# Half of the second layer's message sums moved into its edge stage, and the edge tables moved into the first node stage

**Trace summary.** How to read it: one execution, slowest core, us unless ns; L and a number is a source line. 1 busy time by engine, 2 the same in 40 slices (tenths; PEclk the granted TensorE clock), 3 DMA queues, 4 the chain that set the end, 5 groups by cost and what they waited for, 6 DMA issues and landing times. The chain is left out here.

```text
span 5893.3 us, 107135 instructions
## 1 busy us (share of the span) xinstructions
PE 4031.9 (68%) x30886; PEld 2466.3 (42%) x30886; DVE 3626.1 (62%) x10103; ACT 775.4 (13%) x2216; POOL 3560.2 (60%) x3384
## 2 busy tenths in 40 slices
PE   7278877787788876874444444445444557789999
PEld 4144444444444443643443343444443457623333
DVE  6377767777667775545555555555555533378886
ACT  1011111111111111531111111111111100000000
POOL 0377777777777775007777777777777710044444
PEclk9999999999999998657777777777777789999999
DMA  4355565555655555445555556555555579876764
GB/s 170 107 181 179 181 191 181 182 180 182 188 180 182 180 180 157 162 139 181 179 179 179 178 175 181 180 182 178 179 179 177 178 315 423 352 242 219 225 218 157
DMA packets 501558, 1143.27 MB, mean 194 GB/s; under 512 B 109898, under 2 KB 298396, under 8 KB 475662
## 3 DMA queue, kind: packets, MB, share of 16 engines
q1 hardware_dynamic: 279174, 816.10, 41.0%
q0 software_dynamic: 158672, 282.68, 16.4%
q10 hardware_dynamic: 63618, 43.23, 2.5%
HBM read 764.92 MB, written 376.76 MB: 194 GB/s over the span
## 5 line engine op out<-in xcount | busy, mean ns | idle before, releaser
L1091 POOL DMA_INDIRECT m_table<-e_ms,e_rows x1616 | 1614.4, 999 | 512.0 <-issue 458.7
L523 POOL DMA_INDIRECT e_g<-h_table,e_src x1616 | 1577.1, 976 | 497.8 <-issue 477.1
L99 DVE TENSOR_TENSOR e_pr<-e_pW,e_g 128x128 f32<-128x128 f32 (+1 forms) x4848 | 1043.0, 293 | 591.1 <-DMA e_g<-h_table,e_src 464.5
L1137 PE MATMUL e_pR<-e_bin,e_rest 128*128 128x200 bf16 x808 | 244.3, 302 | 1058.3 <-DVE e_hit L1182 1056.6
L602 PE MATMUL e_pW<-e_fc,e_hid 128*128 128x448 f32 x1616 | 754.0, 594 | 0.0
L1147 PE MATMUL e_pM<-e_yw,e_oh 128*128 128x160 f32 x3232 | 686.7, 368 | 10.7 <-DVE e_oh L1189 10.7
L1147 PEld LDWEIGHTS e_pM<-e_yw,e_oh 128*128 128x128 f32 x3232 | 594.3, 241 | 13.7 <-issue 11.0
L1137 PEld LDWEIGHTS e_pR<-e_bin,e_rest 128*128 128x128 bf16 x808 | 84.5, 105 | 1230.1 <-DVE e_hit L1182 1228.1
L1505 POOL TENSOR_TENSOR u_z<-u_rep,u_a 128x1344 f32<-128x1344 f32 x112 | 342.4, 3057 | 372.4 <-DVE u_z L1529 372.4
L615 PE MATMUL e_pS<-e_pr,e_st 128*32 128x160 f32 x12928 | 541.4, 307 | 22.2 <-DVE e_pr L99 22.1
L615 PEld LDWEIGHTS e_pS<-e_pr,e_st 128*32 128x32 f32 x12928 | 380.8, 112 | 348.1 <-issue 230.3
(11 more groups left out here) (183 smaller groups left out, 5129.2 us busy)
## 6 DMA issues: line engine op xcount, KB each, us to landing
m_table<-e_zero SPq DMA_DIRECT2D x100, 1529.5 KB
n_mb<-m_table SPq DMA_DIRECT2D x98, 1529.5 KB
e_rel<-rel_row SPq DMA_DIRECT2D x202, 512.0 KB
e_attr<-in_attr_row SPq DMA_DIRECT2D x202, 500.0 KB
u_rep<-x_table SPq DMA_DIRECT2D x112, 672.0 KB
e_es<-in_es SPq DMA_DIRECT2D x202, 256.0 KB
u_rep<-x_table SPq DMA_DIRECT2D x112, 448.0 KB
t_table<-e_w ACTq DMA_DIRECT2D x404, 80.0 KB
```

The source lines that it names most:

```text
L99: mult = lambda o, a, b: nc.vector.tensor_tensor(o, a, b, ALU.mult)
L523: nc.gpsimd.indirect_dma_start(G[:, 2 * k + g, t, :], None, scratch["H0"], bass.IndirectOffsetOnAxis(ap=src[:, k, tile:tile + 1], axis=0)) ...
L1091: nc.gpsimd.indirect_dma_start(scratch["M"], bass.IndirectOffsetOnAxis(ap=rows[:, j, t:t + 1], axis=0), MS[:, j, t, :], None).then_inc(sen ...
L1137: nc.tensor.matmul(both_tiles, rest[:, :], pair(g, half), start=False, stop=True, skip_group_check=True)
```

**Timings so far.**

| | before |
|---|---|
| median of 3 runs | 5887.79 us (5885.04 to 5924.36) |
| profiled execution, its own time | 5895.09 us |
| its span | 5893.3 us |
| busy PE / DVE / ACT / POOL | 4031.9 / 3626.1 / 775.4 / 3560.2 us |
| mean DMA rate | 194 GB/s |

**Reference program.**

```python
h = relu(layernorm(x))
x = x + L0_gnn(h, node_vec1, src, dst, edge_attr_4, edge_attr_64, ...)
h = relu(layernorm(x))
# second layer: row = src, col = dst
m0, m1 = _tp(xj0, xj1, e0, e1, ...)      # xj = h[col], e from edge_attr_4
d0, d1 = _lin(xj0, xj1, lm0, lm1)
msgs = merge(m0 + d0, m1 + d1)
agg = segment_sum(msgs, row, num_segments=N)
return h + update(h, agg)
```

**Change tried.** The table of messages gets two parts of 100 buckets with 10 x 128 places each. Loop steps 0 to 50 of the second edge stage write to part 0, steps 51 to 100 to part 1. While the steps of part 1 run, ScalarE issues loads of part 0, two buckets to a step, VectorE makes their one-hot matrices, and TensorE sums them; the sums stay in SBUF (`PART`). The sum stage reads part 1 alone and adds `PART` on VectorE. In the second edge stage the attributes come in two transfers (80 and 45 partitions, one of 125 before), and ScalarE copies each group's attributes to PSUM, from where VectorE reads them. The stage `windows` is gone: its loads and its VectorE work stand in the first node stage, `rdst` is loaded and `rel_row` stored in 96 + 5 partitions where one transfer had 101, and `X` of the first stage is kept as residual, so the middle stage no longer loads it.

```diff
-CAPACITY = 19 * P
+CAPACITY = 10 * P
+PARTS = 2
+PLACES = PARTS * BUCKETS * CAPACITY
+RUN = CAPACITY // P
+CUT = 51
...
 # input_nodes: loads
+            sp.dma_start(dst[:, :, :], io["dst_lane"].rearrange("p (g t) -> p g t", t=GT)).then_inc(dst_in, 16)
+            sp.dma_start(base[:, :], io["dst_first"].to_broadcast([P, GROUPS])).then_inc(dst_in, 16)
+            for a0, a1 in ((0, 96), (96, 101)):
+                sp.dma_start(rdst[a0:a1, :, :], io["dst_row"].rearrange("(a b) (c e) -> a (b c) e", b=2, c=2)[a0:a1, :, :]).then_inc(dst_in, 16)
...
-                weave([(tile, i, 0, True), (norm_step, i + 1, 0, more)])
+                weave([(tile, i, 0, True), (norm_step, i + 1, 0, more), (lambda i, u: window(u), i, 0, isinstance(i, int) and i == 0),
+                       (lambda i, u: sources(u), i, 0, isinstance(i, int) and i == 1)])
...
 # second_by_window
-                sp.dma_start(attr[0:5 * REACH, k, :, :].rearrange("p g e -> p (g e)"),
-                             io["attr_row"][bass.ds(h, 1), :, :].to_broadcast([REACH, 5, HT * P])).then_inc(attr_in[k], 16)
+                for first, count in ((0, 16), (16, REACH - 16)):
+                    sp.dma_start(attr[5 * first:5 * (first + count), k, :, :].rearrange("p g e -> p (g e)"),
+                                 io["attr_row"][bass.ds(h, 1), :, :].to_broadcast([count, 5, HT * P])).then_inc(attr_in[k], 16)
...
+            def part(n, k, j):
+
+                if j == 3:
+                    act.wait_ge(s_done, n + 1)
+                    nc.scalar.activation(PART[:, bass.ds(n, 1), :].rearrange("p o d -> p (o d)"), pS[:, :], ACT.Copy).then_inc(part_ready, 1)
+
+            def load(n, k):
+
+                if isinstance(n, int) and n == 0:
+                    for j in range(RING):
+                        act.wait_ge(sent[j], 16 * GT * CUT)
+                for b in range(2):
+                    act.dma_start(MB[:, k, b, :, :].rearrange("p q d -> p (q d)"),
+                                  runs[bass.ds(2 * n + b, 1), :, :].rearrange("o p d -> (o p) d")).then_inc(m_in[k][b], 16)
+
+            def attributes(q, i, k, g):
+                if g == 0:
+                    act.wait_ge(attr_in[k], 32 * (i + 1))
+                wait_from(act, oh_ready, q - 1)
+                nc.scalar.activation(pA[g][:, :], attr[:, k, g, :], ACT.Copy).then_inc(a_done, 1)
...
+            def sums(n, k, j):
+
+                if j < 3:
+                    return
+                pe.wait_ge(sel_ready, 2 * n + 2)
+                wait_from(pe, part_ready, n)
+                for r in range(RUN):
+                    for b in range(2):
+                        last = nc.tensor.matmul(pS[HALF * b:HALF * b + HALF, :], SEL[:, b, r, :], MB[:, k, b, r, 0:D],
+                                                start=(r == 0), stop=(r == RUN - 1), skip_group_check=True)
+                last.then_inc(s_done, 1)
...
+            def selects(n, k, j):
+
+                if j < 2:
+                    return
+                b = j - 2
+                wait_from(dve, s_done, n)
+                dve.wait_ge(m_in[k][b], 16 * (n // 2 + 1) if isinstance(n, int) else 8 * (n - k) + 16)
+                nc.vector.tensor_tensor(SEL[:, b, :, :], MB[:, k, b, :, D:MW].to_broadcast([P, RUN, HALF]),
+                                        lanes[:, :].unsqueeze(1).to_broadcast([P, RUN, HALF]), ALU.is_equal).then_inc(sel_ready, 1)
...
-                nc.vector.scalar_tensor_tensor(OH[:, g, :], rel[:, k, g, :], node[:, :], attr[:, k, g, :], ALU.is_equal,
+                nc.vector.scalar_tensor_tensor(OH[:, g, :], rel[:, k, g, :], node[:, :], pA[g][:, :], ALU.is_equal,
                                                ALU.mult).then_inc(oh_ready, 1)
...
 # sums_transposed
-        runs = scratch["M"][0:BUCKETS * CAPACITY, :].rearrange("(b p q) d -> b p (q d)", p=P, q=RUN)
+        runs = scratch["M"][BUCKETS * CAPACITY:PLACES, :].rearrange("(b p q) d -> b p (q d)", p=P, q=RUN)
...
+                nc.vector.tensor_tensor(A[:, n % 2, :], pS[n % 2][:, :], PART[:, n, :], ALU.add).then_inc(a_ready, 1)
```

More of the change, by code:

```diff
@@ L181, in input_nodes @@
         zero = sb("n1_zero", [P, 4 * TROW])
+        dst = sb("w_dst", [P, GROUPS, GT], I32)
+        base = sb("w_base", [P, GROUPS], I32)
+        src = sb("w_src", [P, GROUPS * GT], I32)
+        number = sb("w_number", [P, GROUPS * GT], I32)
+        spare = sb("w_spare", [P, 1])
+        low = sb("w_low", [P, GROUPS, GT])
+        high = sb("w_high", [P, GROUPS, GT])
+        up = sb("w_up", [P, GROUPS])
+        good = sb("w_good", [P, 1])
+        rising = sb("w_rising", [P, 1])
+        ones = sb("w_ones", [P, P])
+        rdst = sb("w_rdst", [101, GT, GT * P], I32)
+        rrel = sb("w_rrel", [101, GT, GT * P])
+        pB = ctx.enter_context(nc.psum_tensor("w_pB", [P, 1], FP32))
+        dst_in, rel_out, attr_in = sem("w_dst_in"), sem("w_rel_out"), sem("w_attr_in")
+        links, first_set = sem("w_links"), sem("w_first_set")
+        src_in, spare_set, split, slots_ready = sem("w_src_in"), sem("w_spare_set"), sem("w_split"), sem("w_slots_ready")
+        rel_ready, rrel_ready, delta_ready = sem("w_rel_ready"), sem("w_rrel_ready"), sem("w_delta_ready")
+        good_ready, bad_ready, bad_set = sem("w_good_ready"), sem("w_bad_ready"), sem("w_bad_set")
         pT = [ctx.enter_context(nc.psum_tensor(f"n1_pT{k}", [P, 2, P], FP32)) for k in range(2)]
@@ L205, in _ @@
                 sp.dma_start(wv[V * k:V * k + V, 96 + V * k:96 + V * k + V], io["sc_wv"]).then_inc(w_in, 16)
+            sp.dma_start(X[:, NSUB:TILES, :], x[:, NSUB:TILES, :]).then_inc(x_in, 16)
+            sp.dma_start(src[:, :], io["src_lane"]).then_inc(src_in, 16)
+            sp.dma_start(attr[:, :, :].rearrange("p t c -> p (t c)"), io["attr_lane"]).then_inc(attr_in, 16)
+            sp.wait_ge(rrel_ready, 1)
+            for a0, a1 in ((0, 96), (96, 101)):
+                sp.dma_start(scratch["rel_row"].rearrange("(a b) e -> a (b e)", b=2)[a0:a1, :],
+                             rrel[a0:a1, :, :].rearrange("a g e -> a (g e)")).then_inc(rel_out, 16)
             def rows(i):
@@ L211, in _ @@
             iterate(sp, NIT, rows)
+            sp.wait_ge(rel_out, 32)
+            sp.wait_ge(attr_in, 16)
             sp.wait_ge(h0_out, 16 * NIT)
@@ L329, in body, with window @@
             def body(i, more=True):
-                weave([(tile, i, 0, True), (norm_step, i + 1, 0, more)])
+                weave([(tile, i, 0, True), (norm_step, i + 1, 0, more), (lambda i, u: window(u), i, 0, isinstance(i, int) and i == 0),
+                       (lambda i, u: sources(u), i, 0, isinstance(i, int) and i == 1)])
+            def window(u):
+                if u == 0:
+                    starts = base[:, :].unsqueeze(2).to_broadcast([P, GROUPS, GT])
+                    dve.wait_ge(dst_in, 64)
+                    nc.vector.memset(ones[:, :], 1.0)
+                    nc.vector.tensor_tensor(rel[:, :, :], dst[:, :, :], starts, ALU.subtract).then_inc(rel_ready, 1)
+                elif u == 1:
+                    nc.vector.tensor_tensor(rrel[:, :, :], rdst[:, :, :], rdst[:, :, 0:1].to_broadcast([101, GT, GT * P]),
+                                            ALU.subtract).then_inc(rrel_ready, 1)
+                    nc.vector.memset(delta[:, 0:1], 0.0).then_inc(first_set, 1)
+                    nc.vector.tensor_tensor(delta[:, 1:GROUPS], base[:, 1:GROUPS], base[:, 0:GROUPS - 1],
+                                            ALU.subtract).then_inc(delta_ready, 1)
+                elif u == 2:
+                    dve.wait_ge(first_set, 1)
+                    dve.wait_ge(delta_ready, 1)
+                    nc.vector.tensor_scalar(up[:, :], delta[:, :], 0.0, None, ALU.is_ge).then_inc(links, 1)
+                    dve.wait_ge(links, 1)
+                    nc.vector.tensor_reduce(rising[:, :], up[:, :], AX.X, ALU.add).then_inc(links, 1)
+                    dve.wait_ge(rel_ready, 1)
+                    nc.vector.tensor_scalar(low[:, :, :], rel[:, :, :], 0.0, None, ALU.is_ge).then_inc(links, 1)
+                elif u == 3:
+                    nc.vector.tensor_scalar(high[:, :, :], rel[:, :, :], float(REACH - 1), None, ALU.is_le).then_inc(links, 1)
+                elif u == 4:
+                    dve.wait_ge(links, 4)
+                    nc.vector.tensor_tensor(low[:, :, :], low[:, :, :], high[:, :, :], ALU.mult).then_inc(links, 1)
+                    dve.wait_ge(links, 5)
+                    nc.vector.tensor_scalar(high[:, :, :], dst[:, :, :], float(NPAD), None, ALU.is_ge).then_inc(links, 1)
+                elif u == 5:
+                    dve.wait_ge(links, 6)
+                    nc.vector.tensor_tensor(low[:, :, :], low[:, :, :], high[:, :, :], ALU.max).then_inc(links, 1)
+                else:
+                    dve.wait_ge(links, 7)
+                    nc.vector.tensor_reduce(good[:, :], low[:, :, :], AX.XY, ALU.add).then_inc(links, 1)
+                    dve.wait_ge(links, 8)
```

(130 more changed lines are left out.)

46 lines of the change are left out of this document (21 added, 25 removed).

**Predicted.** It took the sum stage as bound by loads, the first node stage by dependences and the second edge stage by GpSimd: 5888 - 170 - 60 = 5658 us, with the second edge stage at 0; predicted 5655, range 5560 to 5750.

**Outcome.** The edit saved 3.3% of the run time.

| | before | after |
|---|---|---|
| median, runs beside each other | 5904.95 us (4 runs) | 5711.6 us (4 runs, 5678.64 to 5740.27) |
| ratio after to before | | 0.9671, 95% interval 0.9603 to 0.9739 |
| profiled span | 5893.3 us | 5716.2 us |

The account below looks back on a forecast made before the run.

Parts of the forecast that it names:

- Message sums: Sum stage, bound by loads at 422 GB/s: 80.8 MB read in place of 153.5, 170 us off.
- Edge tables: Before the first edge stage: 86 us of exposed work move into the first node stage, adding 25; 60 us off.
- Second edge stage: Stage paced by GpSimd, taking on part 0's loads and sums: 0 net, between 50 us gained and 90 lost.
- may give a little back: Second edge stage: attributes in two transfers and read from PSUM might gain a little time; no separate size given.
- The arithmetic fits beside: Second edge stage: part 0's one-hot matrices and sums fit, with TensorE busy half the time and VectorE 57 per cent.
- The path to a slower kernel: Second edge stage, second half: loads delay landings, 1.5 us for each of 202 groups, 303 us, giving 5961; slower had chance 0.03.

**Why the prediction was right on the whole and wrong in one term.**

The forecast was 5655 us, between 5560 and 5750; the kernel took 5711.6, and 5904.95 before beside it: 193 us gained where the sum had 230. The two profiled executions differ by 177.1 us, and the parts below add up to that. The largest of them that went against the forecast is the second edge stage: 36.4 us that the sum had at 0.

- **Message sums, 170 us off for reading 10 of 19 places with full DMA engines: right.** The main cause of the faster kernel is that the sum stage reads 805 KB a bucket in place of 1529.5 with the DMA engines full in both cases; it went from 410.7 to 244.1 us, 166.6 less. In the three kernels that read 1529.5 KB it took 410.7 to 416.6 us, in the five that read 805 it took 244.1 to 256.4, so the changed kernel's 244.1 is at the low end.
- **Edge tables, 60 us off (86 removed, 25 added to the first node stage): right, a little low.** 67.5 us came off, and with this part alone the kernel took 5833.24 us, 0.9887 of before. The first node stage took 13.9 us more, not 25, and 81.4 of the 95.3 us behind it went. Some 50 us of that stretch had been one engine moving 26 GB/s for a load and a store of 101 partitions.
- **Second edge stage, 0 net: this is the term that failed.** It cost 36.4 us in the profiles, which the margin stated for it (50 gained to 90 lost) held. Two effects lie in it, one on each side: the gain had been called small and the loss was expected from another wait.
- *The gain was undersized.* Attributes read from PSUM "may give a little back": with that part alone the stage took 2065.7 us in place of 2107.2, as each of 1616 scatters took 974 ns in place of 999. In the changed kernel with attributes read from SBUF, its transfers still split, the first half of the stage ran at 1.307 us a scatter as before, and with the copy to PSUM at 1.276. The page "SBUF — State Buffer" of the Trainium skill (section "SBUF: two separate sides") states that a VectorE instruction with two SBUF inputs and a GpSimd one that reads SBUF hold a shared pair of ports exclusively. The 25 ns agree with that; no run here shows the ports themselves.
- *The loss was put on the wrong wait.* The forecast was that loads would hold up the landings of scatters, for which ScalarE's buffers wait. These waits vanished (875.4 us in the second half before, 17.4 after). What came late was the attribute transfer, 213.8 us of waiting, and through ScalarE's copy the one-hot, the places and GpSimd, which starved 65.6 us. With the loads cut to a tenth GpSimd starved 4.0 us and the half ran at 1.296 us a scatter in place of 1.379; with all loads, but attributes read straight from SBUF, it starved 4.8 us. So it takes both: the traffic of the loads, and ScalarE in the chain, where it also stands behind the sums and issues the loads. That the traffic acts through late attributes is what the waits say (213.8 us fell to 22.4 with a tenth of the loads), but no run had them early with all loads in place; and with one of the two loads issued earlier in the step GpSimd's wait fell to 36.6 us while the wait for attributes stayed at 224.2.
- **The arithmetic fits beside: right, at a small price.** The page's group of scatters has GpSimd's busy time in them and its idle time ahead of them:

| kernel | stage, us | in scatters, us | idle before them, us |
|---|---|---|---|
| before | 2107.2 | 1614.4 | 512.0 |
| before, with the attribute part alone | 2065.7 | 1574.1 | 508.4 |
| changed | 2143.6 | 1590.2 | 570.4 |
| changed, a tenth of the loads | 2077.3 | 1586.1 | 508.4 |

Beside the attribute part alone, the changed kernel's stage is 77.9 us longer: 62.0 us of idle time and 16.1 us of longer scatters. With a tenth of the loads the idle time is back at 508.4, with all of TensorE's and VectorE's added work in place, so that work starves nobody. The scatters stay 12.0 us longer; which instruction does that was not tried.
- **Not in the sum:** the middle stage, 15.5 us longer in the profile, and the first edge stage, 5.0 longer. In five kernels whose code is the same up to the end of the middle stage, that stage took 319.1 to 352.9 us, so no run shows that the 15.5 belong to the change. The first edge stage took 2069.8 to 2078.1 us in these five and 2068.5 to 2069.4 in the three with the old table; the changed kernel zeroes 100 pieces of 1610 KB there in place of 1529.5, and whether that is the cause was not tried.
- **The path to a slower kernel** (1.5 us more for each of 202 groups, 303 us) did not come about: the second half has 200 groups (50 steps of four), and each took 0.31 us more than before (4 x 0.078).

**What to carry to other kernels.**

Work whose limit is a full DMA queue is worth moving into a stage paced by another engine, and nearly all of it comes off; but look at which of that stage's small transfers has the least time to land, and keep engines that can stop out of the chain behind it. An extra copy that frees the pacing engine can be a gain on its own and a link too many once something else is added: measure the parts apart, since 41.5 us of gain (2107.2 to 2065.7) and 77.9 of loss (2065.7 to 2143.6) stood here as one number. A transfer of 101 partitions showed as 6.2 per cent of 16 engines in the DMA rows: a share that stays at a sixteenth is worth a look.

**What the runs showed of the hardware that was not expected.**

The middle stage, whose work is the same in all eight kernels but for one early load of the input, took 303.5 to 352.9 us, in the order of TensorE's granted clock: 303.5 at 0.63, 319.1 and 323.2 at 0.59, 334.1 at 0.56, 342.5 at 0.53, 349.6, 350.8 and 352.9 at 0.51. Two of the stretches, of the kernel with the attributes alone and of the changed one:

```profile
2307.60:2611.10 303.50, 223.71 (x978) 166.71 (x978) 155.78 (x532) 136.17 (x527) 8.56 (x8) 0.63 0.47 157
```

```profile
2244.30:2593.90 349.60, 272.29 (x978) 202.26 (x977) 156.78 (x530) 136.36 (x527) 8.74 (x10) 0.51 0.37 125
```

A mean near 0.5 says that most of the stage ran at 1.2 GHz, not 2.4; ahead of it TensorE had been busy in 1644.94 of 2069.4 us at 0.94 in the first of the two kernels and in 1634.90 of 2073.5 us at 0.95 in the second, so what sets the clock of this stage is not seen there. The load is in the kernel at 303.5 as in the one at 334.1, and missing in those at 319.1 and 352.9, so it does not set the order. A good part of the spread between executions of one kernel may come from here; one execution of each kernel was traced, so this is not shown.

The split of the attribute transfer raised the DMA engines' busy share without more bytes: from 0.58 at 179 GB/s to 0.66 at 183 in the first half of the second edge stage, and 0.65 at 179 where VectorE read SBUF. Why was not tried.
